# A causal mask written into the energy banks by ScalarE, a third set of banks for the last pair, and a bias product on GpSimd

## The chip, the core and the metric

The kernel runs on one core of a Trainium2 chip. The metric is the device time of one execution in microseconds; the time before is the median of three runs. The core's engines work in parallel, each through a queue of its own in order: TensorE (PE; PEld is its weight load), VectorE (DVE), ScalarE (ACT), GpSimd (POOL) and SyncE (SP), which here issues all the DMA. They wait for one another through semaphores.

## The reference

Two transformer layers over a batch of 32 sequences of 64 tokens, width 128, 16 heads. Cut to what matters:

```python
def layer0(x, ctx):                       # 16 heads of 8
    x1 = layernorm(x + mha(x, x, causal=True))       # keys past the row's count and cols > rows at -inf
    x2 = layernorm(x1 + mha(x1, ctx, causal=False))
    z = relu(x2 @ fc1.T + b1) @ fc2.T + b2
    return layernorm(x2 + z)

def layer1(q, ctx, bias):                 # 16 heads of 64, keys and values from ctx
    scores = (q @ wq + bq) / 8 @ (ctx @ wk + bk).T + bias + bias
    out = softmax(scores) @ (ctx @ wv + bv) @ wo + bo + q
    return layernorm(out)
```

All arithmetic is in float32; `bias` is a tensor of 32 x 16 x 64 x 64.

## The kernel before

Two sequences make a pair, 128 rows on the 128 partitions, and 16 pairs pass through three chains: A (causal self-attention of layer 0), B (cross-attention and feed-forward of layer 0, called block 1 with A) and C (layer 1, block 2). Each chain is cut into steps, and the text `PLAN` lists all steps of all pairs in one order, such as `A.e#9` (the energies of chain A for pair 9). Every engine walks through the list and executes the steps that are its own, so the list fixes the order in each engine's queue; the semaphores alone fix the times. A helper that is not defined on an engine is skipped there.

PSUM has eight banks of 128 x 512 float32: A has J, E and X, B has J, E and X, C has a pair E0, E1. The steps that the change touches:

- `A.e` (`energy`, TensorE, lines 417 to 443): four products of queries with keys, 64 x 64 by 64 x 512, into the banks E and X of A; then four products of a 64 x 64 identity with `later`, a 0 / -1e30 matrix in bfloat16, which add the causal mask on top. VectorE's `A.max` and `A.sub` read the banks, ScalarE's `A.exp` follows. B.e is the same without the mask.
- `C.k` and `C.ks`: the keys of layer 1, made of one half bank each. From pair 8 on they pass through A's banks E and X, before A.e of the same pair: TensorE writes the bank (L527 to L529), ScalarE copies it out (L731), and A.e waits for that copy (`C.s_ks`).
- `C.bvo` (TensorE, L367): the product of the value bias with the output weights, eight 128 x 128 products, once; VectorE's `C.obias` adds the output bias to it.
- `own` and `place(n)`: chain C works in its own banks and tiles (`own[0]`), and from pair 12 on every odd pair in those of A (`own[1]`), which are done by then. In the last stage `C.x3t` transposes the input of layer 1, `C.q` makes the queries (ScalarE's `C.qs` copies them), `C.e` the energies, VectorE's `C.fadd` adds the bias, `C.max`, GpSimd's `C.sub`, ScalarE's `C.exp`, VectorE's `C.den`, GpSimd's `C.nrm`, TensorE's `C.pt`, `C.zt` and `C.o`, VectorE's `C.y`, and a normalisation close a pair.
- `A.m0` (VectorE, L835 and L838): whether a row of x is all zero, four pairs at a time, from the tile xs.
- `K.warm` and `L.warm`: products of zeros that have no reader, at the start and at the end.

Of the kernel before, what the change touches and what calls it, by code (L numbers as in the profile page):

```python
# [1303 lines left out]
```

## Time and profile before

| | us |
|---|---|
| median of three runs | 341.96 (341.45 to 343.37) |
| the profiled execution | 341.61 |
| its span in the profile | 339.8 |
| TensorE busy | 320.3 (94%) |
| VectorE busy | 291.3 (86%) |
| ScalarE busy | 239.9 (71%) |
| GpSimd busy | 241.6 (71%) |

The span is the stretch from the first to the last record of the profiled execution. A share of busy time is a mean over stages with different limits, so the stretches are looked at one by one. The engines show the time in which an instruction executes; a float32 product shows as two instructions. Where a row gives idle time in square brackets, it names what ended it. The mean granted TensorE clock of the execution was 0.995 of full speed.

### The profile page before, as it was taken

The page shows a single profiled execution, that of the slowest core. Times are in us where ns is not written, and L with a number is a line of the kernel's source. Part 1 is how long each engine was busy: PE and PEld are TensorE (multiplying, and loading weights), DVE is VectorE, ACT ScalarE, POOL GpSimd, SP SyncE. Part 2 cuts the span into 40 slices and gives each one's busy share as a digit, 9 for nine tenths or more (in the row PEclk, how much of TensorE's full clock was granted, in tenths as well). Part 3 has the DMA queues.
Part 4 walks back from the last instruction along what each step waited for, and adds up shares of the span by engine and source line. Part 5 has one row for each costly group of instructions (what it writes and reads, how often), then busy time and mean ns, then how long its engine had stood idle before and what let it go on. Part 6 is the DMA issues. An engine that isn't in the chain of part 4 may idle for free.

```text
span 339.8 us, 13231 instructions
## 1 busy us (share of the span) xinstructions
PE 320.3 (94%) x5328; PEld 252.3 (74%) x5333; DVE 291.3 (86%) x836; ACT 239.9 (71%) x567; POOL 241.6 (71%) x376
## 2 busy tenths in 40 slices
PE   6799999999999989999999999999999999999982
PEld 2467668786869787878878787877878687867762
DVE  3776998999999999999999898989998989885661
ACT  1677768587787867778867876787785978776541
POOL 0453385676898858786978779687778679788773
PEclk9999999999999999999999999999999999999998
DMA  5996000010003000210100040001200040004001
GB/s 154 332 327 210 3 0 2 3 65 4 2 4 133 2 4 2 88 57 12 54 4 3 2 141 4 11 3 33 103 2 5 0 143 3 3 17 136 2 2 31
DMA packets 13180, 17.87 MB, mean 53 GB/s; under 512 B 1601, under 2 KB 10177, under 8 KB 13121
## 3 DMA queue, kind: packets, MB, share of 16 engines
q1 hardware_dynamic: 13120, 17.04, 15.8%
q8 instruction: 42, 0.69, 0.8%
q14 instruction: 18, 0.14, 0.1%
HBM read 15.99 MB, written 1.05 MB: 50 GB/s over the span
## 4 chain that ended last, share of the span: by engine, by line
PE 56%; DVE 26%; ACT 5%; issue 5%; POOL 4%; DMA 1%; SPq 1%; POOLq 0%; ACTq 0%; DVEq 0%
PE C_E L632 5%; PE C_E L577 4%; PE B_E L451 3%; PE C_E L622 3%; PE A_E L432 3%; PE B_E L432 3%; PE C_E L593 2%; DVE A_mx L889 2%; PE A_E L451 2%; DVE A_S L897 2%; PE C_E L609 2%; PE B_E L465 2%; DVE Sc L973 2%; DVE C_den L991 2%; DVE L_xh L943 2%
## 5 line engine op out<-in xcount | busy, mean ns | idle before, releaser
L1025 POOL TENSOR_TENSOR A_kblk<-A_qk,cst 128x1024 f32<-128x1024 f32 x16 | 30.3, 1897 | 25.5 <-DVE A_qk L865 25.4
L1046 POOL TENSOR_TENSOR L_xg<-L_xh,vec_sb 128x128 f32<-128x128 f32 x64 | 29.2, 456 | 15.9 <-DVE L_xh L943 13.9
L1035 POOL TENSOR_TENSOR L_rstd<-L_ve,cst 128x1 f32<-128x1 f32 x64 | 35.1, 548 | 5.0
L1077 POOL TENSOR_TENSOR Sc<-Sc,C_mx 128x512 f32<-128x512 f32 x28 | 29.1, 1046 | 9.4 <-DVE C_mx L983 9.3
L763 ACT ACTIVATE qT<-C_E,bq 128x128 f32<-128x128 f32 x112 | 31.9, 379 | 4.1 <-PE C_E L577 3.9
L1033 POOL TENSOR_TENSOR L_ve<-L_mv,cst 128x1 f32<-128x1 f32 x64 | 12.1, 189 | 29.4 <-DVE L_mv L930 28.8
L1086 POOL TENSOR_TENSOR Pc<-Pc,C_rd 128x512 f32<-128x512 f32 x28 | 29.0, 1043 | 2.8 <-DVE C_rd L993 2.5
L1025 POOL TENSOR_TENSOR B_kblk<-B_qk,cst 128x1024 f32<-128x1024 f32 x16 | 30.3, 1897 | 0.0
L577 PE MATMUL C_E<-x3T,wq_sb 128*128 128x128 f32 x224 | 29.6, 279 | 0.4 <-ACT x3T L755 0.4
L577 PEld LDWEIGHTS C_E<-x3T,wq_sb 128*128 128x128 f32 x224 | 27.0, 192 | 1.1 <-ACT x3T L755 0.7
L632 PE MATMUL C_E<-wo_sb,C_zT 128*128 128x128 f32 x224 | 27.5, 276 | 0.1
L632 PEld LDWEIGHTS C_E<-wo_sb,C_zT 128*128 128x128 f32 x224 | 26.1, 192 | 0.7 <-ACT C_zT L750 0.6
L664 ACT ACTIVATE B_S<-B_S 128x512 f32<-128x512 f32 x32 | 19.8, 634 | 3.7 <-DVE B_S L897 3.5
L889 DVE TENSOR_REDUCE A_mx<-A_E 128x8 f32<-128x512 f32 x32 | 21.0, 680 | 1.6 <-PE A_E L439 1.5
L897 DVE TENSOR_TENSOR A_S<-A_E,A_mx 128x512 f32<-128x512 f32 x32 | 21.4, 683 | 0.3
L670 ACT COPY A_PT<-A_E 128x512 f32<-128x512 f32 x32 | 18.2, 592 | 4.1 <-PE A_E L451 3.7
L897 DVE TENSOR_TENSOR B_S<-B_E,B_mx 128x512 f32<-128x512 f32 x32 | 21.0, 679 | 0.0
L889 DVE TENSOR_REDUCE B_mx<-B_E 128x8 f32<-128x512 f32 x32 | 20.9, 679 | 0.0
L664 ACT ACTIVATE A_S<-A_S 128x512 f32<-128x512 f32 x32 | 20.1, 640 | 1.0 <-DVE A_S L897 1.0
L991 DVE TENSOR_REDUCE C_den<-Pc 128x8 f32<-128x512 f32 x28 | 18.7, 667 | 1.5 <-ACT Pc L771 1.5
L750 ACT COPY C_zT<-C_E 128x512 f32<-128x512 f32 x28 | 15.5, 590 | 6.1 <-PE C_E L622 5.9
L973 DVE TENSOR_TENSOR Sc<-f,C_E 128x512 f32<-128x512 f32 x28 | 18.4, 679 | 0.9 <-PE C_E L593 0.9
(186 smaller groups left out, 1002.4 us busy)
## 6 DMA issues: line engine op xcount, KB each, us to landing
f<-in_fs SPq DMA_DIRECT2D x16, 512.0 KB, 4.0
out<-osb SPq DMA_DIRECT2D x16, 64.0 KB, 1.8
cTs<-in_ctxT SPq DMA_DIRECT2D x1, 768.0 KB, 9.2
...
```

The source lines that it names most:

```text
L577: last = mm(place(n).E[g][:, j * P:(j + 1) * P], wq_sb[:, c:c + P], place(n).x3T[:], start=True, stop=True)
L632: last = mm(place(n).E[0][:, 0:D], place(n).zT[:, j].rearrange("p b c -> p (b c)"), wo_sb[:, j], start=(j == 0), stop=(j == J - 1))
L664: act.activation(v, v, ACT.Exp, scale=float(DK0) ** -0.5).then_inc(a.s_p, 1)
L763: last = act.activation(place(n).qT[:, 4 * g + j], place(n).E[g][:, j * P:(j + 1) * P], ACT.Identity, bias=bq8[:, 4 * g + j:4 * g + j + 1] ...
L889: dve.tensor_reduce(m, heads((a.E, a.X)[hf][:, :]), AX.X, ALU.max).then_inc(a.s_max, 1)
L897: tt(heads(a.S[:, hf * HALF:(hf + 1) * HALF]), heads((a.E, a.X)[hf][:, :]), m.unsqueeze(2).to_broadcast([P, 8, S]), ALU.subtract).then_inc ...
L991: dve.tensor_reduce(d, heads(place(n).P[:, g * HALF:(g + 1) * HALF]), AX.X, ALU.add).then_inc(C.s_den, 1)
L1025: tt(a.kblk[:], a.qk[:, 1].unsqueeze(1).to_broadcast([P, 8, P]), at["rmask"].unsqueeze(2).to_broadcast([P, 8, P]), ALU.mult).then_inc(a.s_ ...
L1035: tt(l.rstd[:], l.ve[:], at["power"], ALU.pow).then_inc(l.s_rstd, 1)
L1046: tt(l.xg[:], l.xh[:], l.g, ALU.mult).then_inc(l.s_xg, 1)
L1077: tt(v, v, place(n).mx[:, 8 * g:8 * g + 8].unsqueeze(2).to_broadcast([P, 8, S]), ALU.subtract).then_inc(C.s_sub, 1)
L1086: tt(pr, pr, place(n).rd[:, 8 * g:8 * g + 8].unsqueeze(2).to_broadcast([P, 8, S]), ALU.mult).then_inc(C.s_nrm, 1)
```

## The change

From pair 8 on ScalarE copies the mask into the banks E and X of A, 128 x 512 each, once the keys have been copied out of them (`A.fill_0`, `A.fill_1`); A.e waits for both fills instead of the key copies, its energy products accumulate on what is there, and its four mask products are left out. For pairs 0 to 7 nothing changes there.

Chain C gets a third place, `own[2]`, with the banks and tiles of B, and pair 15 goes there alone (13 stays in A's, 12 and 14 in C's own). Its transpose waits for the end of chain B's second norm instead of for pair 13. Its normalisation by the row sums moves from GpSimd to VectorE. The idle products at the end are eight groups of three instead of six, go to B's bank J, and wait for the last norm of the feed-forward.

The bias product is made by GpSimd: one product over 128 x 1024, an addition over 128 x 512 and one over 128 x 256, in the tile Pc; TensorE then adds up the two remaining parts over the partitions with a column of ones.

The list of steps is a new one throughout. In each queue most of the order is as before; what differs and is spoken of below is shown.

```diff
-COOL = 6
+COOL = 8
-CONST = dict(ident=P, hmask=H, rmask=H // 2, bsel=2, trow=1, own=2, power=1, eps0=1, eps1=1)
+CONST = dict(ident=P, hmask=H, rmask=H // 2, bsel=2, trow=1, own=2, power=1, eps0=1, eps1=1, ones=1)
...
-        own = [Chain(), Chain()]
+        own = [Chain(), Chain(), Chain()]
         for k, o in enumerate(own):
-            o.EE = (C.EE, A.EE)[k]
+            o.EE = (C.EE, A.EE, Bc.EE)[k]
...
         def place(n):
+            if n == PAIRS - 1:
+                return own[2]
             return own[n % 2 if n >= SPLIT else 0]
...
             def warm_last(n):
...
-                pe.wait_ge(L2.s_xh, PAIRS)
-                idle_products(Bc.X[:, :], 3)
+                pe.wait_ge(L3.s_xh, PAIRS)
+                idle_products(Bc.J[:, :], 3)
 
             def bvo(n):
...
-                pe.wait_ge(w_out, 16 * 2)
+                pe.wait_ge(bvw_ready, 3)
                 pe.wait_ge(C.s_vs, 2 * FIRST)
-                for j in range(J):
-                    last = mm(own[0].E[0][:, 0:D], bv_sb[:, j:j + 1].to_broadcast([P, P]), wo_sb[:, j],
-                              start=(j == 0), stop=(j == J - 1))
+                for j in range(2):
+                    last = mm(own[0].E[0][:, 0:D], at["ones"].to_broadcast([P, P]), own[0].P[:, j * D:(j + 1) * D],
+                              start=(j == 0), stop=(j == 1))
...
-                    if a is A and n >= 2 * FIRST:
-                        pe.wait_ge(C.s_ks, 2 * n + 2)
+                    filled = a is A and n >= 2 * FIRST
+                    if filled:
+                        pe.wait_ge(A.s_later, 2 * (n - 2 * FIRST) + 2)
...
-                                      a.kblk[r, :, S * b:S * b + S], start=True, stop=not causal,
+                                      a.kblk[r, :, S * b:S * b + S], start=not filled, stop=filled or not causal,
                                       skip_group_check=True)
-                    if causal:
+                    if causal and not filled:
...
-                else:
-                    pe.wait_ge(C.s_zts, 2 * n - 2)
+                elif n < PAIRS - 1:
+                    pe.wait_ge(C.s_zts, 2 * n - 2)
+                else:
+                    pe.wait_ge(L2.s_xh, PAIRS)
                 tr(place(n).E[1][:, 0:P], h2[n % RING][:], ident).then_inc(C.s_x3t, 1)
...
+            def fill(g):
+
+                def step(n):
+                    if n == 2 * FIRST:
+                        act.wait_ge(ready, 2)
+                    act.wait_ge(C.s_ks, 2 * n + 1 + g)
+                    act.copy(heads(key_bank(n, g)), later[:].unsqueeze(1).to_broadcast([P, 8, S])).then_inc(A.s_later, 1)
+                return step
...
+            def nrm_last(g):
+
+                def step(n):
+                    if n < PAIRS - 1:
+                        return
+                    dve.wait_ge(C.s_rd, 2 * n + 1 + g)
+                    pr = heads(place(n).P[:, g * HALF:(g + 1) * HALF])
+                    tt(pr, pr, place(n).rd[:, 8 * g:8 * g + 8].unsqueeze(2).to_broadcast([P, 8, S]),
+                       ALU.mult).then_inc(C.s_nrm_last, 1)
+                return step
...
+            def bvw(n):
+                pool.wait_ge(w_out, 16 * 2)
+                w = own[0].P
+                tt(w[:].rearrange("p (j d) -> p j d", d=D), wo_sb[:], bv_sb[:].unsqueeze(2).to_broadcast([P, J, D]),
+                   ALU.mult).then_inc(bvw_ready, 1)
+                pool.wait_ge(bvw_ready, 1)
+                tt(w[:, 0:4 * D], w[:, 0:4 * D], w[:, 4 * D:8 * D], ALU.add).then_inc(bvw_ready, 1)
+                pool.wait_ge(bvw_ready, 2)
+                tt(w[:, 0:2 * D], w[:, 0:2 * D], w[:, 2 * D:4 * D], ALU.add).then_inc(bvw_ready, 1)
...
             def nrm(g):
 
                 def step(n):
+                    if n == PAIRS - 1:
+                        return
```

The order in the queues, before (-) and after (+), at the places spoken of:

```diff
 VectorE, start
-A.v#0 C.wlo#0 A.max_0#0 A.max_1#0 A.q0#1 A.sub_0#0 A.sub_1#0 A.nz#1 A.cut#1 A.v#1 A.m0#0 C.wvlo#0 A.zn#0
+A.v#0 C.wlo#0 A.m0#0 A.max_0#0 A.q0#1 A.max_1#0 A.sub_0#0 A.sub_1#0 A.nz#1 A.cut#1 A.v#1 C.wvlo#0 A.zn#0
 TensorE, start
-K.warm#0 A.qkv#0 K.warm#1 A.e0#0 A.cnt#0 K.warm#2
+A.qkv#0 K.warm#0 A.e0#0 A.cnt#0 K.warm#1 K.warm#2
 GpSimd, second pairs
-B.kblk#0 A.kblk#3 A.rstd#2
+B.kblk#0 C.bvw#0 A.kblk#3 A.rstd#2
 TensorE, bias product
-B.qkv#2 C.bvo#0 B.e0#2 A.qkv#5 B.cnt#2 C.x3t#0 A.e#4 B.f1#1
+B.qkv#2 C.v_1#3 B.e0#2 C.x3t#0 C.bvo#0 B.cnt#2 A.e#4 A.qkv#5 B.f1#1
 TensorE, pair 8
-C.k_0#8 C.pt_0#3 B.z#5 C.pt_1#3 C.k_1#8 B.cnt#6 C.zt#3 A.e#8
+C.k_0#8 B.z#5 B.e0#6 C.pt_0#3 C.pt_1#3 C.k_1#8 A.qkv#9 B.cnt#6 C.zt#3 A.e#8
 TensorE, pair 9
-C.k_0#9 C.k_1#9 C.q_1#5 B.cnt#7 A.e#9
+C.k_0#9 C.k_1#9 C.q_1#5 A.qkv#10 B.e0#7 A.e#9
 ScalarE, pair 9
-C.qs_0#5 C.exp_1#4 C.ks_0#9 C.ks_1#9 C.qs_1#5
+C.qs_0#5 C.ks_0#9 C.ks_1#9 A.fill_0#9 A.fill_1#9 C.qs_1#5
 TensorE, end
-C.zt#13 C.e#14 C.o#13 C.x3t#15 C.q_0#15 C.q_1#15 L.warm#2 L.warm#5 C.pt_0#14 C.e#15
+C.e#14 C.zt#13 L.warm#4 C.x3t#15 C.q_0#15 C.q_1#15 C.o#13 C.e#15 C.pt_0#14
 VectorE, end
-C.max_1#15 C.xh#13 C.den_0#15 C.den_1#15 C.y#14
+C.max_1#15 C.den_0#15 C.nrm_0#15 C.den_1#15 C.nrm_1#15 C.y#14
```

## Rows read from the trace of the kernel before

**Rows 1.** Busy time by stretch: stretch, length, PE, PEld, DVE, ACT, POOL, clock, DMA share.

```profile
30.00:62.00 32.00, 31.64 (x394) 23.21 (x387) 27.47 (x88) 22.02 (x47) 18.28 (x29) 1.00 0.03 10
62.00:120.00 58.00, 56.97 (x1066) 45.33 (x1059) 56.05 (x164) 44.89 (x114) 45.29 (x68) 1.00 0.10 31
...
305.00:339.80 34.80, 25.71 (x462) 21.03 (x464) 17.83 (x47) 15.01 (x38) 23.20 (x41) 0.95 0.14 43
120.00:296.00 176.00, 172.46 (x3020) 141.72 (x3017) 163.47 (x475) 133.46 (x325) 136.58 (x217) 1.00 0.10 32
```

**Rows 2.** TensorE in order of time around A.e#8, A.e#15, B.e#9: start, length, engine, line.

```profile
132.42 1.04 PE L432 MATMUL A_E<-A_kblk,A_qk 64*64 64x512 f32 x8
...
133.84 1.16 PE L593 MATMUL C_E<-kT,qT 64*64 64x64 f32 x64 [0.17 <-issue]
...
265.38 1.09 PE L432 MATMUL A_E<-A_kblk,A_qk 64*64 64x512 f32 x8
...
266.62 0.33 PE L496 MATMUL B_J<-cst,x 128*128 128x128 f32 x1
...
154.24 1.09 PE L432 MATMUL B_E<-B_kblk,B_qk 64*64 64x512 f32 x8
155.26 0.49 PE L503 MATMUL B_J<-x2T,fc1T_sb 128*128 128x128 f32 x2
```

**Rows 3.** ScalarE's groups by form: busy, mean ns of one, idle before.

```profile
L670 ACT COPY A_PT<-A_E 128x512 f32<-128x512 f32 x32 | 18.2, 592 | 4.1 <-PE A_E L451 3.7
```

**Rows 4.** All engines in order of time, around the keys of pair 9.

```profile
146.03 0.45 PE L397 MATMUL B_J<-Wv_sb,xc 128*64 128x64 f32 x8
...
147.98 1.29 ACT L731 ACTIVATE kT<-A_E,bk_sb 128x512 f32<-128x512 f32 x2
...
148.35 1.05 PE L577 MATMUL C_E<-x3T,wq_sb 128*128 128x128 f32 x8
...
149.42 1.09 PE L432 MATMUL A_E<-A_kblk,A_qk 64*64 64x512 f32 x8
```

**Rows 5.** All engines in order of time, around the bias product.

```profile
57.95 2.02 PE L367 MATMUL C_E<-wo_sb,bv_sb 128*128 128x128 f32 x16
...
59.90 0.40 DVE L943 TENSOR_SCALAR L_xh<-A_E,L_mv,L_rstd 128x128 f32<-128x128 f32 x1
...
61.24 1.09 PE L432 MATMUL A_E<-A_kblk,A_qk 64*64 64x512 f32 x8
```

**Rows 6.** GpSimd in order of time, its product for A.e#3.

```profile
42.45 1.90 POOL L1025 TENSOR_TENSOR A_kblk<-A_qk,cst 128x1024 f32<-128x1024 f32 x1 [5.37 <-DVE A_qk L865]
```

**Rows 7.** The start: DMA issue of xs, time to its landing, VectorE and GpSimd.

```profile
6.38 0.43 SPq L290 DMA_DIRECT2D xs<-in_x  x1
...
xs<-in_x SPq DMA_DIRECT2D x1, 256.0 KB, 6.7
...
12.81 1.29 DVE L889 TENSOR_REDUCE A_mx<-A_E 128x8 f32<-128x512 f32 x2 [0.41 <-PE A_E L439]
...
17.42 1.90 POOL L1025 TENSOR_TENSOR A_kblk<-A_qk,cst 128x1024 f32<-128x1024 f32 x1 [3.89 <-DVE A_qk L865]
...
18.54 0.81 DVE L838 TENSOR_SCALAR m0s<-am 128x4 f32<-128x4 f32 x1
```

**Rows 8.** The end, all engines in order of time; then a VectorE group by form.

```profile
315.18 0.55 POOL L1053 TENSOR_TENSOR h<-L_xg,vec_sb 128x128 f32<-128x128 f32 x1
...
316.38 0.27 PE L564 MATMUL A_E<-cst,h 128*128 128x128 f32 x1
...
325.74 0.69 DVE L991 TENSOR_REDUCE C_den<-A_S 128x8 f32<-128x512 f32 x1 [0.59 <-ACT A_S L771]
326.46 0.20 DVE L993 RECIPROCAL C_rd<-C_den 128x8 f32<-128x8 f32 x1
326.75 2.05 POOL L1086 TENSOR_TENSOR A_S<-A_S,C_rd 128x512 f32<-128x512 f32 x2 [0.28 <-DVE C_rd L993]
...
L897 DVE TENSOR_TENSOR B_S<-B_E,B_mx 128x512 f32<-128x512 f32 x32 | 21.0, 679 | 0.0
```

More of the change, by code:

```diff
@@ new lines @@
+C.k_1#6 A.max_0#2 B.cm#1 A.q0#3 B.tr#1 A.sub_0#2 A.e0#3 C.bvw#0 B.xts#1 A.max_1#2 C.ks_1#6 B.e#0 A.nz#3
+A.exp_0#2 A.sub_1#2 A.cnt#3 B.qkv#1 B.max_0#0 A.exp_1#2 A.pt_0#2 B.max_1#0 B.qk#1 A.pt_1#2 A.pts_0#2 B.sub_0#0
+C.k_0#7 A.pts_1#2 A.v#3 B.exp_0#0 A.pv_0#2 A.pv_1#2 B.q0#1 B.sub_1#0 B.e0#1 A.zts#2 A.cut#3 B.exp_1#0 A.z#2
+B.pt_0#0 C.ks_0#7 A.kblk#3 A.zn#2 B.pt_1#0 B.pts_0#0 B.nz#1 C.k_1#7 A.y#2 B.pts_1#0 A.st#2 B.cnt#1 B.pv_0#0
+C.ks_1#7 B.v#1 B.pv_1#0 A.rstd#2 A.qkv#4 B.cut#1 B.zts#0 B.z#0 A.xh#2 B.kblk#1 B.zn#0 A.e#3 B.y#0 B.st#0
@@ new lines @@
+B.xts#2 B.zn#1 B.qkv#2 A.y#3 C.v_1#3 A.st#3 B.qk#2 B.y#1 C.vs_0#3 B.q0#2 A.rstd#3 B.st#1 B.e0#2 C.vs_1#3 A.v#4
+B.rstd#1 C.x3t#0 B.nz#2 C.bvo#0 A.xh#3 C.x3ts#0 B.cnt#2 B.xh#1 A.e#4 C.obias#0 B.gb#1 B.cut#2 B.v#2 A.qkv#5
+B.kblk#2 A.max_0#4 B.f1#1 C.q_0#0 B.f1s#1 A.max_1#4 A.qk#5 A.sub_0#4 B.f2#1 C.qs_0#0 A.gb#3 B.e#2 A.sub_1#4
+A.q0#5 A.exp_0#4 B.am#3 C.q_1#0 B.max_0#2 B.f2s#1 A.exp_1#4 B.max_1#2 B.f3#1 C.qs_1#0 A.pt_0#4 B.y3#1 A.pt_1#4
+B.sub_0#2 A.pts_0#4 C.e#0 B.3st#1 A.pts_1#4 B.sub_1#2 B.exp_0#2 B.3rstd#1 A.pv_0#4 C.fadd_0#0 B.cm#3 A.pv_1#4
@@ new lines @@
+A.pv_0#7 A.pv_1#7 C.gb#0 B.max_1#5 C.x3t#4 A.zts#7 B.tr#6 B.sub_0#5 C.x3ts#4 C.o#2 B.xts#6 C.x3c#2 C.store#0
+C.max_0#3 B.exp_0#5 C.loadf#2 B.sub_1#5 C.sub_0#3 A.nz#8 A.z#7 B.exp_1#5 C.xh#1 B.pt_0#5 C.max_1#3 C.exp_0#3
+B.qkv#6 C.y#2 C.sub_1#3 B.pt_1#5 B.pts_0#5 A.zn#7 C.q_0#4 B.pts_1#5 A.y#7 A.st#7 B.qk#6 C.exp_1#3 B.pv_0#5
+C.den_0#3 A.rstd#7 B.pv_1#5 C.qs_0#4 A.cnt#8 C.q_1#4 B.q0#6 C.nrm_0#3 A.xh#7 C.den_1#3 C.k_0#8 B.zts#5
+C.qs_1#4 A.cut#8 B.z#5 C.nrm_1#3 B.e0#6 A.v#8 C.ks_0#8 C.pt_0#3 B.zn#5 A.kblk#8 A.fill_0#8 C.pt_1#3 B.y#5
@@ new lines @@
+B.max_1#6 A.z#8 C.x3c#3 B.sub_0#6 C.o#3 C.sub_0#4 B.sub_1#6 B.exp_0#6 B.3xh#5 B.exp_1#6 A.zn#8 B.3gb#5 B.tr#7
+C.exp_0#4 B.pt_0#6 C.max_1#4 B.xts#7 B.pt_1#6 B.pts_0#6 A.y#8 C.sub_1#4 C.x3t#5 A.st#8 B.qkv#7 B.pts_1#6
+A.nz#9 B.pv_0#6 C.y#3 C.x3ts#5 B.pv_1#6 C.den_0#4 A.rstd#8 A.cnt#9 C.q_0#5 B.zts#6 C.exp_1#4 A.xh#8 C.nrm_0#4
+A.cut#9 B.qk#7 B.z#6 C.k_0#9 C.qs_0#5 B.zn#6 A.gb#8 C.k_1#9 B.q0#7 B.y#6 C.ks_0#9 A.v#9 C.q_1#5 A.kblk#9
+C.ks_1#9 B.st#6 A.m0#12 A.fill_0#9 A.qkv#10 A.fill_1#9 B.e0#7 C.den_1#4 C.qs_1#5 B.rstd#6 A.e#9 B.nz#7
@@ new lines @@
+B.sub_1#8 B.exp_0#8 A.z#10 C.max_1#6 B.exp_1#8 C.x3t#7 B.qkv#9 C.y#5 C.x3ts#7 B.pt_0#8 C.sub_1#6 A.zn#10
+B.pt_1#8 B.pts_0#8 A.y#10 C.q_0#7 C.x3c#6 A.st#10 B.qk#9 B.pts_1#8 C.den_0#6 A.rstd#10 B.pv_0#8 C.qs_0#7
+B.pv_1#8 B.q0#9 A.cnt#11 C.nrm_0#6 A.xh#10 C.q_1#7 A.cut#11 B.zts#8 C.exp_1#6 C.k_0#11 A.v#11 A.kblk#11
+C.qs_1#7 C.den_1#6 B.z#8 C.k_1#11 B.zn#8 C.ks_0#11 A.qkv#12 C.nrm_1#6 C.ks_1#11 B.y#8 C.pt_0#6 B.st#8
+A.fill_0#11 B.e0#9 C.st#5 B.rstd#8 A.fill_1#11 C.pt_1#6 B.nz#9 C.pts_0#6 B.cnt#9 A.gb#10 B.xh#8 A.e#11
@@ new lines @@
+C.x3c#7 A.cnt#13 C.x3t#9 A.zts#12 B.qkv#11 C.sub_1#8 C.y#7 C.x3ts#9 C.den_0#8 B.exp_1#10 A.z#12 C.q_0#9
+B.qk#11 A.zn#12 C.exp_1#8 C.nrm_0#8 B.pt_1#10 B.q0#11 B.pts_0#10 A.y#12 C.q_1#9 A.st#12 B.pts_1#10 C.den_1#8
+C.qs_0#9 A.rstd#12 B.pv_0#10 B.pv_1#10 C.x3c#8 A.xh#12 B.e0#11 C.qs_1#9 C.st#7 C.nrm_1#8 C.k_0#13 B.nz#11
+A.cut#13 B.zts#10 A.gb#12 C.pt_0#8 A.v#13 C.ks_0#13 C.pt_1#8 C.pts_0#8 A.kblk#13 B.z#10 B.am#12 B.cnt#11
+C.k_1#13 A.fill_0#13 B.zn#10 C.pts_1#8 A.qkv#14 B.y#10 C.ks_1#13 B.st#10 C.zt#8 B.v#11 B.rstd#10 A.fill_1#13
@@ new lines @@
+A.y#13 B.xts#12 C.y#8 B.pt_1#11 A.nz#14 B.pts_0#11 C.x3c#9 A.st#13 B.qkv#12 B.pts_1#11 C.max_1#9 C.x3t#10
+A.rstd#13 A.cnt#14 B.pv_0#11 B.qk#12 B.pv_1#11 B.q0#12 C.sub_1#9 A.xh#13 B.e0#12 B.zts#11 A.cut#14 C.exp_0#9
+B.z#11 C.k_0#14 B.nz#12 C.x3ts#10 A.kblk#14 C.exp_1#9 B.zn#11 C.k_1#14 B.y#11 C.ks_0#14 B.st#11 B.cnt#12
+C.q_0#10 A.fill_0#14 C.den_0#9 B.rstd#11 C.ks_1#14 C.q_1#10 A.v#14 C.qs_0#10 C.nrm_0#9 B.xh#11 A.qkv#15
+B.cut#12 C.v_0#12 B.gb#11 A.fill_1#14 C.den_1#9 C.qs_1#10 A.e#14 B.v#12 C.nrm_1#9 B.f1#11 A.max_0#14 C.pt_0#9
```

311 lines of the change are left out of this document (141 added, 170 removed).

## The prediction

> **What bounds the kernel now.** I read the stretches first, then the order of single instructions around each edit, because the edits sit in different stages. From 30 us to 305 us TensorE is hardly ever idle: 31.64 of 32 us, 56.97 of 58, 172.46 of 176 [rows 1]. VectorE is the next one, and it is close: 56.05 of 58 us between 62 and 120, and 163.47 of 176 after that, while ScalarE has 42.5 us of 176 free [rows 1]. So work that leaves TensorE after 120 us is worth its full length until VectorE closes the gap of 9 us; work that leaves it around 60 us is worth less, because VectorE is at 97% in the stage behind it. In the last 35 us TensorE is busy for 25.71 only [rows 1]: that is one latency chain of the last pair, and only links of that chain count there. The profiled execution took 341.61 us around a span of 339.8; the sum below is made against that, and the median of the three runs, 341.96, lies 0.35 above it, so the difference carries over.
>
> **The change part by part.**
>
> *Mask products.* From pair 8 on step A.e loses its four mask products, for eight pairs. Their price is read as start of A.e to start of the next step's product: 133.84 - 132.42 = 1.42 us in the first of the eight and 266.62 - 265.38 = 1.24 in the last; the eight lie between 1.10 and 1.42 with a mean of 1.26 [rows 2]. B.e is the same four energy products without a mask and takes 155.26 - 154.24 = 1.02 [rows 2]. So 0.24 a pair, 8 x 0.24 = 1.9 us off a saturated TensorE. Ends: 8 x (1.10 - 1.02) = 0.6 and 8 x 0.40 = 3.2. Taken: -1.9, the mean.
>
> *Fills.* ScalarE gets 16 copies of 128x512 into the banks. No row shows such a copy into PSUM from a broadcast; the nearest is the 128x512 copy at 592 ns [rows 3], and a 128x512 activation out of a key bank takes 1.29 / 2 = 0.65 [rows 4]. Sixteen at 0.59 are 9.4 us (10.3 at 0.65), which lifts ScalarE from 133.5 to about 143 of 176: it has the room. What counts is the wait. A.e used to wait for the key copies (C.ks) and now waits for the fill behind the second of them; queued behind A.e on TensorE is everything, since its queue is in order. In pair 9 before, the two key copies ran 147.98 to 149.27 and A.e began at 149.42 [rows 4]: there was no slack, so the added fill has to be covered by moved steps. In the new order TensorE has A.qkv, B.cnt and C.zt between C.k_1 and A.e in pair 8; C.q_1, A.qkv and B.e0 in pair 9; five small steps in pairs 10 and 11; C.zt, A.qkv and more in 12 and 13; query and value steps in 14 and 15. Half of C.q is 0.9 to 1.05 us [rows 4]; A.qkv and B.e0 together I put at 1.0, an estimate from B.e0's 0.45 with its short tail [rows 4]. So pair 9 has about 2.0 us of cover against 0.65 + 2 x 0.59 = 1.8 us of ScalarE work, if ScalarE is on time; but C.qs_0, four activations, stands ahead of the key copies and can make it late. In the other pairs only one fill, or a longer list, stands there. I take one stall of 0.3 in all. Ends: nothing, and 0.6 in each of the eight pairs (one copy late every time), 4.8.
>
> *Bias product.* C.bvo shrinks from 16 to 4 instructions on TensorE: 2.02 us become 2.02 x 4 / 16 = 0.5, so 1.5 leaves [rows 5]. Not all of it can be cashed: A.e#4, the next large step, began at 61.24 and waits for the norm that VectorE wrote from 59.90 to 60.30 [rows 5]; 0.9 is all that can move up. A.qkv#5 (about 0.5) now stands behind A.e#4 and finds its room later. Then comes the stage with VectorE at 97%. Taken -0.8; ends -1.5 and 0.
>
> *The same product on GpSimd.* C.bvw is one instruction over 128x1024, one over 128x512 and one over 128x256: by the 1.90 of the 128x1024 product [rows 6] and halves of it, 3.4 us. It stands between B.kblk#0 and A.kblk#3 on GpSimd, and in front of A.kblk#3 that queue was idle for 5.37 us [rows 6]. Its wait for the two output-weight loads is moved from TensorE's queue to GpSimd's; DMA is nearly still there (share 0.03) [rows 1], so the loads are in. Cost 0; without that gap it would hold A.kblk#3, and A.e#3 with it, by up to 3.4.
>
> A VectorE instruction over four elements, m0s, ran from 18.54 to 19.35, 0.81 us, and ended with the GpSimd product that ran from 17.42 to 19.32 [rows 7]. The Trainium skill, page "SBUF — State Buffer", section "Who interferes with whom", says that the two engines share a port pair as an exclusive lock and that the loser waits for the whole instruction. The row agrees. By the row alone C.bvw costs nothing, by that rule it can hold a VectorE instruction by up to one GpSimd instruction; the sum would be about 1.9 us smaller in gain. That is the third rival.
>
> *Head.* A.qkv#0 goes ahead of a pair of idle products; no gain is booked, since m0 is the stronger edit: A.m0#0 now stands on VectorE ahead of A.max_0#0. It waits for the xs load, issued at 6.38 and landing 6.7 us later, about 13.1 [rows 7]; with a reduce of 0.65 and a short m0s the first maximum starts near 14.0 instead of 12.81 [rows 7]. Against that, the same two instructions leave the stretch after 17.8, where they delayed wv_lo and the first normalisation. Ends 0 and +1.2; taken +0.3, nearer to 0, as the exponentials behind it waited for ScalarE's key copies anyway.
>
> *Last pair.* Pair 15 of block 2 uses B's banks and need not wait for pair 13. Its transpose ran at 316.38, right behind C.o#13, while its input h was written by 315.18 + 0.55 = 315.73 [rows 8]; at most 0.6 us is won. Normalising on VectorE: two sums, two reciprocals and two products in a row from 325.74 are 2 x (0.69 + 0.20 + 0.68) = 3.1, ending at 328.9, against GpSimd's end at 326.75 + 2.05 = 328.8 [rows 8]; that is a loss of 0.1. C.o#13 moves behind the last pair's query step, where TensorE waited for ScalarE. The two more idle products, and the new place of all eight, lie in waits too, and the granted clock, 1.00 up to 305 us and 0.95 after (of 2.4 GHz) [rows 1], leaves them little to win. Taken 0; ends -0.6 and +0.5.
>
> SP's queue has some loads and stores in another order; each load still waits for the same addition two pairs ahead of its reader, and a stored buffer is written again two pairs later: cost 0.
>
> Sum: -1.9 + 0.3 - 0.8 + 0 + 0.3 + 0 = -2.1. So 341.61 - 2.1 = 339.5 as the profiled execution, and 341.96 - 2.1 = 339.8 as the median.
>
> **The rivals.**
>
> *VectorE takes over.* For: it is 97% busy in 62 to 120 and 93% after [rows 1], and the change takes nothing off it but adds two products. Then the bias saving vanishes and only a third of the mask saving comes through: -0.6 + 0.3 + 0.3 = 0, 342.0. Against: after 120 us its idle time is 12.5 us and the mask saving only 1.9.
>
> *Slower: TensorE stands at A.e for the fill.* One mechanism, one place: A.e of pairs 8 to 15, held by the last fill. It decides from a stall of 0.24 a pair on, where it has eaten the mask saving. With ScalarE late by one copy in each pair, 0.6 x 8 = 4.8 - 1.9 = +2.9; with the bias product's -0.8 and the head's +0.3 it ends at 344.4. For: there was no slack between key copies and A.e [rows 4]. Against: ScalarE has 42 us of 176 free [rows 1], and the steps named above are moved into the gap.
>
> *The shared lock.* C.bvw holds VectorE by 1.9 us in a stage where VectorE is full: 339.8 + 1.9 = 341.7. For: the 0.81 of m0s [rows 7]. Against: the maxima and subtractions that fill VectorE there read their large operand from PSUM, by the code, and a single held instruction is the most that one GpSimd instruction can cost.
>
> *Everything lands.* No stall, the bias product in full, 0.6 at the last pair, head 0: -1.9 - 1.5 - 0.6 = -4.0, 338.0.
>
> That the change does not do what it says (the products still run, or the fill is not in front of A.e) the diff excludes.
>
> **How the numbers follow.** Forecast 339.8 (338.8 to 340.8): 0.44. Everything lands: 0.15. VectorE takes over: 0.22. Shared lock: 0.05. Slower by the fill: 0.14. About 0.5%, 1.7 us, is what a measurement of this kernel can tell from no change; faster means below 340.25, slower above 343.67. The forecast case lies for 0.73 of its width below 340.25: 0.73 x 0.44 + 0.15 + 0.03 of VectorE's case = 0.50 faster; slower 0.14; the rest, 0.36, no difference. The range takes in "everything lands" with 0.6 more from the masks' upper end, and on the other side VectorE's case with 0.9 for the head's upper end, 337.4 to 342.9; it leaves out most of the fill case.
>
> **What would show it.** Masks right: A.e to the next step about 1.02 us in pairs 8 to 15. Fills right: copies of about 0.6 us, 16 of them, and no idle TensorE ahead of A.e; wrong: a wait of TensorE on ScalarE at the energy line there. Bias right: four instructions in 0.5 us and A.e#4 less than 1 us earlier. Head: the first maximum near 14.0 and the end of the first pair unmoved. Last pair: the last transpose right behind h. The prediction is wrong if TensorE's idle time between 62 and 296 grows by as much as its work shrinks, or if VectorE's idle time there falls by more than the span does.

## The result, and the profile after

The kernel after takes 342.89 us (342.34 to 343.43), the kernel before 341.77 in the same job: a ratio of 1.0025, 95% interval 1.0016 to 1.0033. That is slower by about 0.85 us, inside the half per cent that I called no difference, and against a forecast of 2.1 us faster; 342.89 is at the very upper end of the range (342.9). The profiled execution of after spans 340.8 us, that of before 339.8. Every trace is of one execution, so a time that a step has in a trace need not be that of the median.

Busy time by stretch in the kernel after, with the columns of [rows 1]:

```profile
30.00:62.00 32.00, 31.13 (x401) 21.88 (x402) 28.38 (x91) 22.49 (x48) 21.72 (x30) 1.00 0.05 18
62.00:120.00 58.00, 56.86 (x1061) 45.08 (x1054) 55.86 (x166) 44.21 (x112) 45.19 (x67) 1.00 0.07 21
120.00:296.00 176.00, 172.43 (x2985) 140.32 (x2984) 161.45 (x468) 141.05 (x340) 137.67 (x219) 1.00 0.12 37
305.00:340.80 35.80, 28.44 (x501) 22.31 (x501) 20.65 (x51) 15.80 (x40) 22.26 (x42) 0.99 0.08 26
```

TensorE no longer has the mask products after 120 us and is as busy there as before: it is idle for 3.57 of 176 us, against 3.54. VectorE has not taken over: it is idle for 176 - 161.5 = 14.5 us there, against 12.5. So neither of the two signs of being wrong that the forecast named has come: from 62 to 296 us TensorE is idle for 4.72 us, against 4.56. These rows cannot show the loss, because a stretch between two fixed times does not end at the same piece of work in the two kernels.

So the loss has to be found step by step. I took the start of each step's first product on TensorE in both traces; where all work ahead of a step is the same but for the parts removed, the difference is how late the kernel is. At five such steps (us later than before; negative is earlier):

| | A.e#1 (23 us) | B.e#4 (98) | B.e#13 (267) | C.o#12 (306) | C.o#15 (333) |
|---|---|---|---|---|---|
| after | +0.70 | +0.27 | +0.75 | +1.08 | +0.94 |

Read as stages: the head loses 0.70; 23 to 98 us, with the bias product, gives back 0.43; 98 to 267 us, with the masks, loses 0.48 where 1.6 was to be won; then 0.33 is lost, and 0.14 won in the last pair.

The parts themselves look as forecast. TensorE and ScalarE at A.e#8, in order of time (an answer to [rows 2]), and the group of all fills (to [rows 3]: busy, mean ns of one, idle before):

```profile
132.46 0.59 ACT L676 CAST A_E<-later 128x512 f32<-128x512 bf16 x1
133.20 1.09 PE L437 MATMUL A_E<-A_kblk,A_qk 64*64 64x512 f32 x8
134.22 0.50 PE L553 MATMUL B_E<-wv_hi,cT_hi 128*128 128x512 f32 x1
```

```profile
L676 ACT CAST A_E<-later 128x512 f32<-128x512 bf16 x16 | 9.3, 600 | 0.3
```

This A.e takes 134.22 - 133.20 = 1.02, the 1.02 that B.e had (0.91 in pairs 10 to 12); a fill takes 0.60. The second fill ended at 133.05, and A.e#8 began 0.15 behind it: it stood for the fill, a little.

TensorE in order of time some 120 us later:

```profile
252.85 1.16 PE L600 MATMUL C_E<-kT,qT 64*64 64x64 f32 x64
253.94 0.69 PE L470 MATMUL A_E<-A_PT,A_V 128*32 128x64 f32 x32
254.57 0.23 PE L416 MATMUL A_J<-A_nz,ofb 128*128 128x16 bf16 x2
255.86 0.18 PE L418 MATMUL A_J<-ofb,A_nz 128*128 128x2 bf16 x1 [1.06 <-issue]
```

Here TensorE stands for 1.06 us inside step A.cnt#15, between its second and its third product, and no semaphore released it ("issue"); the code has no wait between these three products. TensorE in the kernel before, at C.e#10 (the same step as the first line above) and at A.cnt#15:

```profile
253.19 1.52 PE L593 MATMUL C_E<-kT,qT 64*64 64x64 f32 x64
...
255.27 0.23 PE L412 MATMUL A_J<-A_nz,ofb 128*128 128x16 bf16 x2
255.34 0.17 PE L414 MATMUL A_J<-ofb,A_nz 128*128 128x2 bf16 x1
```

There is no gap in A.cnt#15 there. But C.e#10, 64 products with no wait between them, takes 1.52 us where the kernel after takes 1.16: a small stall of the same kind, as will be seen. The forecast had no place for either.

### The profile page after: what moved, and what is told of

The parts are those of the page before. It is cut to its first block, busy times and chain, and to the rows that moved or that the text cites. A ratio compares the mean times of both kernels' runs of the same rounds, so it can differ in the third digit from the quotient of the medians.

```text
span 340.8 us, 13170 instructions
## 1 busy us (share of the span) xinstructions
PE 322.9 (95%) x5289; PEld 251.2 (74%) x5295; DVE 293.4 (86%) x838; ACT 247.5 (73%) x583; POOL 243.0 (71%) x377
## 3 DMA queue, kind: packets, MB, share of 16 engines
HBM read 15.99 MB, written 1.05 MB: 50 GB/s over the span
## 4 chain that ended last, share of the span: by engine, by line
PE 53%; DVE 26%; POOL 10%; issue 6%; ACT 2%; DMA 1%; SPq 1%; POOLq 0%; ACTq 0%; DVEq 0%
PE C_E L584 5%; PE C_E L642 4%; PE B_E L437 3%; PE C_E L632 3%; PE C_E L600 3%; PE A_E L437 3%; PE B_E L456 3%; DVE C_mx L1002 3%; DVE B_mx L908 3%; PE A_E L456 2%; POOL A_kblk L1055 2%; POOL L_rstd L1065 2%; PE C_E L619 2%; DVE B_S L916 2%; DVE Sc L992 2%
## 5 line engine op out<-in xcount | busy, mean ns | idle before, releaser
L790 ACT ACTIVATE Pc<-Sc 128x512 f32<-128x512 f32 x28 | 17.7, 633 | 7.9 <-POOL Sc L1117 7.8
L689 ACT COPY B_PT<-B_E 128x512 f32<-128x512 f32 x32 | 17.8, 593 | 1.4 <-PE B_E L456 1.1
```

## The experiments

The first question: do the parts lose, or the order that came with them (the whole PLAN was rewritten)? My theory after comparing the traces was the order: the parts gain, the order loses. The rival: the parts gain nothing.

**e1, e2, e3: the parts in the old order.**

```diff
-... C.ks_0#8 ... C.ks_1#8 ...
+... C.ks_0#8 A.fill_0#8 ... C.ks_1#8 A.fill_1#8 ...
-... A.e0#3 B.xts#1 ...
+... A.e0#3 C.bvw#0 B.xts#1 ...
```

e2 has the first edit with the code of the fills, e3 the second with the bias code, e1 both and the last pair's code (first closing idle products behind C.zts_1#13).

> All three parts of the change, but the steps stand in the order of the kernel before, with only the new steps put in: each fill right behind its key copy, C.bvw#0 behind A.e0#3, the first closing idle products behind C.zts_1#13 and two more near the end. If the new order is what lost the gain (the head with A.m0#0 ahead of the first maximum, 0.7 us, and the stretches behind it), this is 1.5 to 3 us faster than the kernel before, about 339.5. If the parts themselves gain nothing, because VectorE or the fills' waits take over, it is within 0.5 us of the kernel after, about 342.5.

> The kernel before with the fills alone: ScalarE writes the mask into the two banks from pair 8 on, each fill right behind its key copy, and the mask products of those pairs go; all other steps as before. If mask products are worth their length on TensorE: 1.2 to 1.9 us faster, about 340.2. If VectorE or a stall at A.e takes their place: within 0.4 us of the kernel before, or slower by up to 2.

> The kernel before with the bias product alone: GpSimd weighs and folds the output weights behind B.kblk#0 (3.9 us in the trace of the kernel after), and C.bvo is 4 instructions for 16. If its time on TensorE can be cashed: 0.5 to 1.4 us faster. If the stretch of 42 to 65 us loses it again (there the lag of the kernel after grew by 1.0 us), because GpSimd's work stands in the way of VectorE or because A.e#4 waits for VectorE anyway: within 0.3 us of the kernel before, or up to 0.5 slower.

Measured: e1 350.25 us, 1.0247 [1.0231, 1.0264]; e2 347.85, 1.0182 [1.0168, 1.0195]; e3 341.48, 0.9998 [0.9984, 1.0012]. The theory fell at once: in the old order the fills cost 6 us. All engines at A.e#9 in e2, and its longest wait of TensorE at this line (us in total, times, longest):

```profile
150.07 0.68 ACT L742 ACTIVATE kT<-A_E,bk_sb 128x512 f32<-128x512 f32 x1
150.78 0.59 ACT L668 CAST A_E<-later 128x512 f32<-128x512 bf16 x1
151.48 0.24 PEld L434 LDWEIGHTS A_E<-A_kblk,A_qk 64*64 64x64 f32 x8 [1.30 <-issue]
151.51 1.09 PE L434 MATMUL A_E<-A_kblk,A_qk 64*64 64x512 f32 x8 [1.23 <-ACT A_E L668]
```

```profile
PE A_E L434 <- ACT A_E L668: 6.5, 7, 1.3
```

That is my second rival, mechanism and place: the fill is the last link of the chain key product, key copy, fill, A.e, and TensorE stands for it, 6.5 us in seven pairs. The new order draws the key steps forward, and is needed for that. e3 says that the bias product gains nothing in the old order: A.e#4 began at 61.26 there, 61.24 before, since TensorE now waited 0.80 us for VectorE ahead of A.qkv#5, just in front of it. TensorE in e3:

```profile
60.13 0.49 PE L387 MATMUL A_J<-xTs,Wq_sb 128*128 128x128 f32 x2 [0.80 <-DVE A_V L880]
...
61.26 1.09 PE L433 MATMUL A_E<-A_kblk,A_qk 64*64 64x512 f32 x8
```

e3's trace is of an execution of 343.10 us, 1.6 above its median, and is level with the kernel before up to C.o#15. The 1.5 us come in there: the 16 products of C.o#15 took 3.58 us for 2.05, at a granted clock of 0.50 (1.2 for 2.4 GHz) for 3.4 us from 332.8 on. TensorE at C.o#15, before and then e3:

```profile
332.54 2.05 PE L632 MATMUL A_E<-wo_sb,wk_sb 128*128 128x128 f32 x16 [1.19 <-ACT wk_sb L750]
```

```profile
332.50 3.58 PE L633 MATMUL A_E<-wo_sb,wk_sb 128*128 128x128 f32 x16 [1.19 <-ACT wk_sb L751]
```

That is as much as this execution lies above its median, so the times of one program can differ by 1.5 us through the clock of its last products alone.

**e4: the new order with the old parts.** Fills and GpSimd's bias product are taken out of the kernel after; masks in all pairs and 16 instructions in C.bvo are back.

```diff
-A.fill_0#8 ... A.fill_1#15 C.bvw#0
-                    if causal and not filled:
+                    if causal:
```

> The kernel after without fills and without the GpSimd bias product: mask products in all pairs and the 16-instruction C.bvo, in the new order and with the new last pair. This prices the order. If the order loses what the parts gain: 2 to 4 us slower than the kernel before, about 345. If the order is neutral and the parts give nothing: within 0.5 us of the kernel before.

343.34 us, 1.0062 [1.0040, 1.0084]: the order, with the new last pair, costs 1.75 us, and fills and bias product give back over half (after is at 1.0025). TensorE at the bias product, e4 and then after:

```profile
60.42 2.01 PE L371 MATMUL C_E<-wo_sb,bv_sb 128*128 128x128 f32 x16
62.42 1.09 PE L436 MATMUL A_E<-A_kblk,A_qk 64*64 64x512 f32 x8
```

```profile
60.43 0.67 PE L371 MATMUL C_E<-Pc,cst 128*128 128x128 f32 x4
61.09 1.09 PE L437 MATMUL A_E<-A_kblk,A_qk 64*64 64x512 f32 x8
```

In this order the product ends right at A.e#4, and 2.00 - 0.66 = 1.34 us are cashed in full. But without it the new order is 0.75 us later at 98 us than at 23 (e4: +0.70, then +1.45); the part pays 1.2, of which 0.75 is the order's debt.

**e5, e6, e7: how far the old order reaches.** The kernel after, all parts, with a beginning in the order of before (and the new steps put in as in e1), up to A.e#1, B.e#2 and A.e#7.

```diff
-A.qkv#0 K.warm#0 A.qk#0 ... A.m0#0 C.k_0#0 ... A.e#1
+K.warm#0 A.qkv#0 K.warm#1 ... A.v#1 ... A.m0#0 ... A.e#1
```

> The kernel after (all three parts) with the steps up to A.e#1 in the order of the kernel before (A.m0#0 behind A.v#1, the idle products where they were), and all later steps in the new order. If the head costs the 0.7 us that A.e#1 was late by: about 0.7 us faster than the kernel after, level with the kernel before. If later waits of VectorE swallow that: the same as the kernel after, 342.9.

> As the run before it, with the old order up to B.e#2 (about 64 us), C.bvw#0 put in behind A.e0#3. The lag against the work taken away grew by about 2.0 us up to there in the kernel after. If the order of this stretch does it: 1.5 to 2 us faster than the kernel after, about 341. If the bias product itself loses it: no faster than the run before it.

> As before, with the old order up to A.e#7 (about 112 us), so that the new order has only the pairs with fills and the end. The lag was flat between 64 and 160 us: as the run before it within 0.3 us. If it is slower, the new order's steps of pairs 8 and 9, taken forward, are what makes room for the fills.

e5: 341.80, 0.9985 [0.9971, 0.9999]; e6: 343.16, 1.0018 [1.0003, 1.0034]; e7: 342.67, 1.0018 [0.9998, 1.0038]. The head's 0.7 us is real and its removal brings about 1. e6 lost 0.81 right behind its seam (-0.06 at 65 us, +0.75 at 98) and says little of the order as a whole. e7's twelve times lay in three clumps, 340.6 to 340.8, 342.1 to 342.9 and 343.6 to 344.0, and its trace, of an execution of 340.62, has no gap at A.cnt#15; e5's and e6's have it (1.34 and 1.05 us).

**e8: the last pair alone, in the old order.**

```diff
-... B.gb#15 ... B.f1#15 L.warm#4 B.f1s#15 ...
+... C.zts_1#13 L.warm#4 ...
```

> The kernel before with the last part alone: pair 15 of block 2 in B's banks, its two normalising products on VectorE, eight closing groups of idle products behind C.zts_1#13 in place of six. Old order else. Forecast 0 (-0.6 to +0.5). All three parts in the old order were 2.4 us slower than the fills alone, and the bias product was neutral, so if the parts add up this is about 2.4 us slower than the kernel before; if it is neutral, the three parts disturb each other.

342.89, 1.0019 [1.0006, 1.0032]; TensorE at C.o#13:

```profile
314.94 0.59 PE L351 MATMUL B_J<-blank 128*128 128x512 bf16 x2 [0.49 <-DVE L_xh L952]
315.37 0.83 PE L641 MATMUL A_E<-wo_sb,wk_sb 128*128 128x128 f32 x6
```

The loss is of my own making: the idle products wait for VectorE ahead of C.o#13, which is 0.88 late (315.37 for 314.49 before). The part itself is neutral in the kernel after: from C.o#12 to C.o#15 it takes 333.48 - 306.59 = 26.89 us, before 27.03. e1, with all parts, and e2, with the fills alone, lay 2.4 us apart; this loss explains 0.65 to 0.9 of that, and the rest stays open.

**e9, e10, e11: moving the instruction stream.** Is the gap at A.cnt#15 a hidden wait, or was TensorE out of instructions? The DMA part of the profile of after counts what the engines' programs were fetched by:

```profile
q8 instruction: 42, 0.69, 0.9%
q14 instruction: 18, 0.15, 0.1%
```

The first line has 42 transfers of 16 KB; TensorE executes 5289 products and 5295 weight loads, 252 for each transfer. In the kernel after one of them started at 253.34, took 1.0 us, and the gap ended 1.5 us behind it. So I shifted the stream: the early idle products cut into four narrower ones, the same columns and 114 more instructions.

```diff
-idle_products(Bc.X[:, :], 7)
+idle_products(Bc.X[:, :], 7, 4)
-idle_products(Bc.X[:, :], 2).then_inc(warmed, 1)
+idle_products(Bc.X[:, :], 2, 4).then_inc(warmed, 1)
```

e9 is the kernel after, e10 the kernel e5, e11 the kernel before, each with this edit.

> The kernel after, but each of the idle products at the start and in the K.warm groups (19 of 512 columns) is cut into four of 128 columns: the same columns on TensorE, and 114 more instructions (a weight load and a product each) ahead of all later ones. In the kernel after, TensorE stood 1.2 us between the two halves of A.cnt#15 (254.6 to 255.9 us) with no releaser in the profile, right behind a late 16 KB instruction transfer (253.3); the same gap stands in two of the three runs with this order. If the stall comes from the instruction stream, which is fetched in blocks of about 256 TensorE instructions, it goes from this place or comes at another one, and the time falls by about 1.2 us, to 341.7. If it is a hidden wait of A.cnt#15 itself, it stays, and so does the time, 342.9.

> The kernel with the old order up to A.e#1 and the new one behind, with the same cut of the idle products. Without it, it ran in 341.8 and its trace has the same gap of 1.34 us at A.cnt#15. By the instruction stream: about 340.6, faster than the kernel before by 1 to 1.4 us. By a hidden wait of the step: 341.8 again.

> The control: the kernel before with the same cut of its idle products, nothing else. If the cut itself costs or gains something at the start, it shows here as a difference from the kernel before. Expected: within 0.4 us of it, as its trace has no gap like the one at A.cnt#15, unless the moved blocks bring one (+1.2).

e9: 342.01, 0.9993 [0.9978, 1.0008]; e10: 341.20, 0.9970 [0.9954, 0.9986]; both without the gap. e11: 342.84, 1.0023 [1.0008, 1.0038], 0.7 of it lost in the head; and its trace has a new gap. TensorE in e11, step C.e#14, 64 products of one step with no wait between them:

```profile
313.71 1.15 PE L595 MATMUL C_E<-kT,qT 64*64 64x64 f32 x61
315.91 0.33 PE L595 MATMUL C_E<-kT,qT 64*64 64x64 f32 x3 [1.05 <-issue]
```

Nothing the program waits for can stand between the 61st and the 62nd of them. With one instruction transfer at 313.1, this looks like TensorE short of instructions.

The place of the gaps settles it. Count the records of TensorE in order (products, weight loads and semaphore waits): the product behind the gap has 8128 of them in front of it in the kernel after, and in all nine traces with a gap of 0.9 us or more the count is 191 to 194 above a multiple of 256, at A.cnt#15 and at C.e#14, with the cut and without (a few records are missing from each trace). In all nine the gap ends 1.26 to 1.52 us behind the end of a 16 KB transfer. The small stall in C.e#10 of the kernel before stands at such a place too (192 above a multiple), 1.25 us behind the end of a transfer. So TensorE stops where one block of 256 instructions ends and the next came late.

**e12, e13, e14: what the head's 0.7 us is.** In the kernel after, A.m0#0 stands ahead of the first maximum, and the idle products behind A.qkv#0. e12 puts the first back, e13 the second, e14 the second with the cut of e9.

```diff
 e12
-A.e#0 A.m0#0 C.k_0#0
+A.e#0 C.k_0#0 ... A.v#1 A.m0#0
 e13, e14
-A.qkv#0 K.warm#0 A.qk#0
+K.warm#4 A.qkv#0 K.warm#0 A.qk#0
```

> The kernel after with one step moved back: A.m0#0 behind A.v#1, as before; the idle products stay at their new places. If A.m0#0 ahead of the first maximum is the whole loss of the head (0.70 us at A.e#1): 0.7 us faster than the kernel after, 342.2. If the idle products behind A.cnt#0 (granted clock down to half in part of 8 to 12 us, A.e#0 0.38 late) are it: A.e#1 stays 0.4 or more late, and the time at 342.5 to 342.9.

> The kernel after with one group of idle products moved: K.warm#4 stands first of all steps, so that TensorE's order up to A.qkv#1 is the one before (a pair of idle products ahead of A.qkv#0 and between it and A.e0#0); A.m0#0 stays ahead of the first maximum. If the head's loss is the low clock (0.50 granted from 9 to 12 us in all four runs with A.qkv#0 first, 1.00 in all five with the old order): clock 1.00 there, A.e#1 at most 0.3 late, and 0.4 to 0.7 us faster than the kernel after, if the gap at A.cnt#15 stays as it is. If A.m0#0 is it, as forecast: A.e#1 stays 0.7 late.

> Both repairs of the kernel after: K.warm#4 first, and the idle products cut into four (114 more TensorE instructions, which took the gap away from A.cnt#15 twice). All three parts and the new order stay. If the head's clock and the instruction stream are what the kernel after lost: about 341.1, 0.5 to 1 us faster than the kernel before; if not, 342 or more.

e12: 342.83, 1.0025 [1.0009, 1.0042]; e13: 342.94, 1.0019 [0.9999, 1.0039]; e14: 342.21, 0.9996 [0.9983, 1.0010]. None brings what was expected of it alone, and the traces say why. Granted clock in 9 to 12 us (eighth column), after and then e12:

```profile
9.00:12.00 3.00, 3.00 (x13) 1.71 (x15) 2.41 (x5) 1.46 (x2) 2.44 (x2) 0.50 1.00 343
```

```profile
9.00:12.00 3.00, 3.00 (x10) 1.60 (x8) 2.71 (x5) 1.38 (x2) 2.22 (x2) 0.50 0.97 319
```

In e13 it is 1.00 there, as in e14 and before:

```profile
9.00:12.00 3.00, 1.99 (x13) 0.92 (x14) 2.44 (x4) 1.30 (x2) 2.60 (x2) 1.00 0.96 337
```

So the place of the idle products does decide the clock (1.2 for 2.4 GHz; ahead of A.e0#0 TensorE had stood for 1.41 us in after and for 1.66 in e12, for 0.88 before and 1.05 in e13); in e12 this made A.e#0 0.87 and A.e#1 1.44 late. But with the clock at 1.00, e14 has A.e#1 0.71 late all the same (e13, where xs landed 0.6 later, 1.33). VectorE, GpSimd and TensorE at the start of the kernel after (answers to [rows 7]):

```profile
13.24 0.69 DVE L854 TENSOR_REDUCE am<-xs 128x4 f32<-128x512 f32 x1 [0.70 <-DMA xs<-in_x]
14.04 0.69 DVE L908 TENSOR_REDUCE A_mx<-A_E 128x8 f32<-128x512 f32 x1
...
18.19 1.90 POOL L1055 TENSOR_TENSOR A_kblk<-A_qk,cst 128x1024 f32<-128x1024 f32 x1 [4.53 <-DVE A_qk L884]
18.60 2.57 DVE L837 TENSOR_TENSOR wv_lo<-wv_sb,wv_hi 128x1024 fp32r<-128x1024 f32 x1
...
24.19 1.09 PE L437 MATMUL A_E<-A_kblk,A_qk 64*64 64x512 f32 x8 [0.72 <-DVE L_xh L962]
```

The xs load lands at 13.2 and the first maximum follows at 14.04, for 12.81. That is 1.23 late, but A.m0#0 is then out of the way later: wv_lo starts 0.66 earlier than before, at 18.60. VectorE's wv_lo before, and then in e14:

```profile
19.26 1.21 DVE L818 TENSOR_TENSOR wv_lo<-wv_sb,wv_hi 128x1024 fp32r<-128x1024 f32 x1
```

```profile
18.61 2.57 DVE L839 TENSOR_TENSOR wv_lo<-wv_sb,wv_hi 128x1024 fp32r<-128x1024 f32 x1
```

In the kernel after it meets GpSimd's product, which runs to 20.09, and takes 2.57 us for 1.21: it ends 0.70 later than before. Before, the short m0s met that product and bore the wait (0.81 for 0.17), and wv_lo ran behind it. In e14 wv_lo takes 2.57 again, in e13 2.58; in e12, with the old place of A.m0#0, 1.21. The Trainium skill, page "SBUF — State Buffer", section "Who interferes with whom", says that the two engines share a port pair as an exclusive lock and that a VectorE instruction with two inputs in SBUF contends with a GpSimd instruction that reads SBUF. The row agrees: wv_lo ends 1.08 us behind the GpSimd product, near the 1.21 that it takes alone.

**e15: what the fills are worth without the gap.** e10 with the mask products in all pairs again, no fills.

```diff
-A.fill_0#8 ... A.fill_1#15
```

> The best kernel so far (old order up to A.e#1, new behind, idle products cut into four; 341.2) without the fills: the mask products stay on TensorE in all pairs. Prices the fills without the gap at A.cnt#15, if this kernel has none. If the 1.9 us of mask products are cashed: 1.6 to 1.9 us slower, 343. If, as the comparison of the traces says, waits at A.e and behind it give most back: 0.3 to 0.8 slower, 341.7.

341.70, 0.9989 [0.9974, 1.0003], no gap: 0.5 us slower than e10. From the start of A.e to the next step, e10 takes 0.17 to 0.22 us less in each of eight pairs, 1.65 in all, and 0.5 to 0.6 us arrive: from 98 to 267 us e10 wins 0.54 and e15 loses 0.04. Busy time from B.e#4 to B.e#13, e10 and then e15, with the columns of [rows 1]:

```profile
97.37:265.94 168.57, 166.50 (x2866) 134.38 (x2858) 157.85 (x461) 135.23 (x324) 133.03 (x208) 1.00 0.10 34
```

```profile
97.60:266.75 169.15, 167.47 (x2897) 135.20 (x2890) 158.00 (x461) 127.54 (x308) 133.21 (x208) 1.00 0.11 34
```

TensorE's busy time falls by 0.97 us and its idle time grows by 0.4, and 0.58 is left. Between the two traces A.e starts late by 0.15, 0.09, 0.07 and 0.19 in pairs 8, 9, 10 and 13, B.f1#8 by 0.22, the rest in amounts under 0.1. In just these four pairs A.e begins 0.14 us behind the end of the second fill, in the others 0.25 to 0.51: there it is the fill that TensorE waits for. ScalarE and TensorE in e10 at A.e#8:

```profile
131.80 0.59 ACT L678 CAST A_E<-later 128x512 f32<-128x512 bf16 x1
132.53 1.09 PE L439 MATMUL A_E<-A_kblk,A_qk 64*64 64x512 f32 x8
```

**e16, e17: the clumps of e7.** e16 is e7 once more, for a second trace; e17 is e7 with the cut idle products.

> The kernel with the old order up to A.e#7 once more, for a second trace: its times lay at 340.6 to 340.8, at 342.1 to 342.9 and at 343.6 to 344.0, and the one trace taken was of 340.62 and had no gap at A.cnt#15. If gaps of the instruction stream make the levels: a time at one of the upper levels comes with one or two gaps of 1 to 1.5 us without a releaser, and nothing else is longer. If not, the time is spread over many steps.

> The kernel with the old order up to A.e#7 and the new one behind, with the idle products cut into four. Without the cut its two traces were of 340.62 (no gap) and 342.28 (one gap of 1.34 us at A.cnt#15 and nothing else longer), and its times lay on three levels up to 344.0. If the levels are stalls of the instruction stream at places that the cut moves away from: one level, about 340.8, the fastest kernel here, 1 us faster than the kernel before. If the levels have another cause: they stay, with a median near 342.5.

e16 ran in 342.28. It is the same program as e7's 340.62, and from 20 to 253 us the two traces are within 0.3 us of each other. TensorE there, in e16 and then in e7:

```profile
254.04 0.23 PE L416 MATMUL A_J<-A_nz,ofb 128*128 128x16 bf16 x2
255.60 0.18 PE L418 MATMUL A_J<-ofb,A_nz 128*128 128x2 bf16 x1 [1.34 <-issue]
```

```profile
253.75 0.23 PE L416 MATMUL A_J<-A_nz,ofb 128*128 128x16 bf16 x2
253.82 0.17 PE L418 MATMUL A_J<-ofb,A_nz 128*128 128x2 bf16 x1
```

Behind it e16 is 1.65 us later than e7 and stays so: the difference in time is 1.66, and 1.5 of it comes in at this gap. The instruction transfer ahead of this step started at 250.51 in e7 and at 252.82 in e16. e17: 341.02, 0.9962 [0.9945, 0.9978], eleven of twelve times within 340.8 to 341.6, no gap. It is the fastest kernel here, 0.4% faster than the kernel before. The clump at 343.6 to 344.0 was never traced; it lies 1.5 us above the middle one, as e3's trace does above e3's median, but whether the clock at C.o#15 makes it is not shown.

How late each kernel is against before, as in the first table, and the gaps without a releaser of 0.9 us or more:

| kernel | A.e#1 | B.e#4 | B.e#13 | C.o#15 | gap of TensorE, us | ratio |
|---|---|---|---|---|---|---|
| e1 all, old order | +0.02 | -0.04 | +5.65 | +7.92 | 1.32 in C.e#14 | 1.0247 |
| e2 fills, old order | +0.08 | +0.09 | +5.89 | +6.88 | 0.91 in C.e#14 | 1.0182 |
| e3 bias, old order | +0.06 | +0.02 | -0.05 | -0.04 | none | 0.9998 |
| e4 order alone | +0.70 | +1.45 | +1.50 | +1.68 | none | 1.0062 |
| e5 new from 23 us | +0.04 | -0.42 | +0.32 | +0.49 | 1.34 in A.cnt#15 | 0.9985 |
| e6 new from 64 us | +0.02 | +0.75 | +1.25 | +1.44 | 1.05 in A.cnt#15 | 1.0018 |
| e7 new from 115 us | -0.03 | -0.10 | -1.15 | -0.98 | none | 1.0018 |
| e16 the same | -0.04 | -0.12 | +0.50 | +0.68 | 1.34 in A.cnt#15 | - |
| e8 last pair, old order | -0.03 | 0.00 | +0.11 | +1.08 | none | 1.0019 |
| e9 after, cut | +1.21 | +0.83 | +0.30 | +0.74 | none | 0.9993 |
| e10 = e5, cut | -0.01 | -0.40 | -0.94 | -0.50 | none | 0.9970 |
| e11 before, cut | +0.71 | +0.83 | +0.50 | +1.73 | 1.05 in C.e#14 | 1.0023 |
| e12 A.m0#0 back | +1.44 | +1.00 | +1.80 | +1.98 | 1.33 in A.cnt#15 | 1.0025 |
| e13 idle back | +1.33 | +0.88 | +1.62 | +1.79 | 1.34 in A.cnt#15 | 1.0019 |
| e14 idle back, cut | +0.71 | +0.32 | -0.31 | -0.12 | none | 0.9996 |
| e15 = e10, no fills | +0.23 | -0.17 | -0.13 | +0.06 | none | 0.9989 |
| e17 = e7, cut | 0.00 | +0.08 | -0.90 | -0.70 | none | 0.9962 |

## Why the prediction was wrong, step by step

The sum was -2.1 and the trace of after says +0.94 at C.o#15, 3.04 more. The step that failed first is the worth of the time that the masks set free on TensorE; a loss of the same size, the gap, had no term at all. By stage:

- **Masks and fills: -1.6 forecast, about -0.55 measured.** The step that failed is "work that leaves TensorE after 120 us is worth its full length until VectorE closes the gap of 9 us": 1.65 us left TensorE and 0.55 arrived, with VectorE idle for longer than before. 0.5 came back at four A.e that waited for the fill, 0.22 at B.f1#8, and the rest in pieces too small to place. Busy shares of a stretch said that there was room; they could not say that each single A.e has it. Two sizes were off besides: the masks take 1.65 in the same order, not 1.9 (two of the eight lengths read before held 0.17 us of idle time), and the fill's stall is 0.5, not 0.3. Together 1.06 of the miss.
- **A gap without a releaser: not forecast, 1.0 us.** From 98 to 267 us, after loses 0.48, and e10, without the gap, wins 0.54. Fewer instructions and another order moved TensorE's program against its transfers. The profile of before has such a stall in C.e#10, but 0.36 us of it only, and I had not looked for it. It makes the change slower rather than level: e9 has it moved, and is at 0.9993, which is no difference. Even so it is not the 2.1 us faster that were forecast.
- **Bias product: -0.8 forecast, -0.43 measured in the stage.** The product took 0.67 for the 0.5 forecast. The bound was the wrong wait: by the norm ahead of A.e#4, 0.9 could move up, but in the old order TensorE stands ahead of A.qkv#5 for VectorE's last reading of A's bank J (A_V, 59.65 to 60.07 in e3), and nothing at all is cashed. In the new order 1.34 is cashed, and 0.75 of it goes for the order's own loss, which I had put at nothing. 0.37 of the miss.
- **Head: +0.3 forecast, +0.70 measured.** The first maximum came at 14.04 for the 14.0 forecast. The value was taken near the lower end because m0's two instructions leave the stretch behind 17.8, where they were said to delay wv_lo. In fact m0s had kept wv_lo out of GpSimd's product, and without it wv_lo met that product and ended 0.70 later. 0.40 of the miss.
- **Order behind 267 us: 0 forecast, +0.33.** It is +0.32 in e4, so it belongs to the order; I did not look for its place. **Last pair: 0 forecast, -0.14.** C.bvw on GpSimd cost nothing, as forecast, with 3.92 us for 3.4 and still 1.34 us of idle time ahead of A.kblk#3, where [rows 6] had 5.37.

The sum of these is 1.06 + 1.02 + 0.37 + 0.40 + 0.33 - 0.14 = 3.04.

Of the rivals, "VectorE takes over" came nearest in time (342.0) and was wrong in its cause. "TensorE stands at A.e for the fill" names what the fills do in the order of before, with 6.5 us of waits where I had put 4.8; the diff's new order avoids nearly all of that. I weighed that order as one that moves steps into gaps, and never priced it: e4 puts it, with the new last pair, at 1.75 us; in its trace 0.70 of that is the head, 0.75 lies between 23 and 98 us and 0.32 between 267 and 306. The shared lock was real, at wv_lo in the head and not at C.bvw, beside which VectorE's products over 128x512 took 0.68 to 0.69 us, as before.
